# The third layer's scatters of a graph network: one TensorE increment a group, running totals taken from the first convolution, three groups of lag

### What does this kernel compute?

```
def _cgconv(x, src, dst, attr, Wf, bf, Ws, bs):
    z = concatenate([x[dst], x[src], attr], axis=-1)
    m = sigmoid(z @ Wf + bf) * softplus(z @ Ws + bs)
    return segment_sum(m, dst) + x
...
# third layer, h = layernorm(x + two convolutions)
Wh = h @ W + b
row, col = src, dst
sim = cosine(Wh[row], Wh[col])
base = adj_v * softplus(deg_coeff[0] * deg_v + deg_coeff[1]) * (row != col)
prop_pos = segment_sum((base * relu(sim))[:, None] * Wh[col], row)
prop_neg = segment_sum((base * -relu(-sim))[:, None] * Wh[col], row)
out = layernorm(h + scale * (c[0] * prop_pos + c[1] * prop_neg + c[2] * Wh))
```

### Which lines change?

In the first convolution `count` now puts each group's own counts into PSUM, `add_counts` adds them to running totals in SBUF (moved there from the third layer), and one row of the totals ahead of each group is stored to DRAM. In the third layer that row is loaded again beside the buckets' starts, and `rank` adds the two by a matmul over two rows; `count_group`, the third layer's `add_counts` and the semaphores between them are gone. TensorE there signals once a group, at the end of `turn_first`, and VectorE's `place_group` and ScalarE's `fill_put` wait on that signal of the group three later. The turned rows and the turned-back rows have two PSUM banks each. `place_group` runs five groups behind in VectorE's order, ahead of the marks and the scan, where it ran two behind and after them.

```diff
+RANK_LAG = 3
+        totals_d = dram("bucket_totals", [GROUPS, CB])
-        reached = tile(NB, CB)
+        totals = tile(NB, CB)
+        ps_first = (ps_inj, ps_g)
+        ps_back = (ps_gv[:, 0, 0], ps_gv[:, 0, 1])
+        running = (tmp, total)
+        def step_done(engine, h, buf, back=0):
+            engine.wait_ge(s_injt, done(2, h, buf, back - RANK_LAG))
+        def last_steps(h, buf):
+            return isinstance(h, int) and h * NB + buf >= GROUPS - RANK_LAG
...
+                def store_totals(h, buf):
+                    sp.wait_ge(s_run, h * NB + (buf + 1))
+                    load(totals_d[ds(h * NB + buf, 1), :], running[buf % 2][0:1, 0:CB], s_run_st[buf % 2])
+                def load_totals(h, buf):
+                    if not at_start(h):
+                        step_done(sp, h, buf, NB)
+                    load(totals[0:1, buf], totals_d[ds(h * NB + buf, 1), :], s_totals[buf])
...
             def turn_inj(layer, h, buf):
                 pe.wait_ge(s_load[buf], loaded(16, layer, h))
-                pe.wait_ge(s_scan, done(layer, h, buf, 1))
+                first_use = at_start(h) and buf == 0
+                pe.wait_ge(s_scan, done(layer, h, buf, 2 if layer == 2 and not first_use else 1))
+                to = ps_first[buf % 2] if layer == 2 else ps_inj
...
                 def count(h, buf):
                     pe.wait_ge(s_hot, done(0, h, buf))
+                    pe.wait_ge(s_run, h * NB + (buf + 1))
                     for k in range(2):
-                        mm = pe.matmul(ps_pos[:, 0:CB], ones_b[:], hot[:, buf, k * CB:(k + 1) * CB],
-                                       start=at_start(h) and buf + k == 0,
-                                       stop=isinstance(h, int) and (h, buf, k) == (TRIPS - 1, NB - 1, 1))
+                        mm = pe.matmul(ps_pos[:, 0:CB], ones_b[:], hot[:, buf, k * CB:(k + 1) * CB], start=k == 0,
+                                       stop=k == 1)
                     mm.then_inc(s_counted, 1)
...
-            def count_group(h, buf):
-                pe.wait_ge(s_hot, done(1, h, buf))
-                pe.wait_ge(s_reached, done(0, h, buf, 1))
-                for k in range(2):
-                    mm = pe.matmul(ps_counts[buf % 2][:, 0:CB], ones_b[:], hot[:, buf, k * CB:(k + 1) * CB],
-                                   start=k == 0, stop=k == 1)
-                mm.then_inc(s_counted, 1)
             def turn_back(h, buf):
                 pe.wait_ge(s_scan, done(2, h, buf))
-                pe.wait_ge(s_sq, done(0, h, buf, 1))
+                pe.wait_ge(s_sq, done(0, h, buf, 2))
                 for j in range(TILES):
-                    mm = pe.transpose(ps_g[:, j * P:(j + 1) * P], turned(xd_t[:, buf % 2], j), ident[:])
-                mm.then_inc(s_wt, 1)
+                    pe.transpose(ps_back[buf % 2][:, j * P:(j + 1) * P], turned(G[:, buf], j), ident[:])
             def rank(h, buf):
...
-                pe.wait_ge(s_reached, done(0, h, buf))
+                pe.wait_ge(s_hot, done(1, h, buf))
+                pe.wait_ge(s_totals[buf], h * 16 + 16)
                 for k in range(2):
                     pe.wait_ge(s_ranked[k], done(0, h, buf, 2))
                     to = ps_ranks[buf % 2][k][:, 0:CB]
-                    pe.matmul(to, last_row, reached[:, buf], start=True, stop=False)
+                    pe.matmul(to, ones[0:2, :], totals[0:2, buf], start=True, stop=False)
                     if k:
                         pe.matmul(to, ones_b[:], hot[:, buf, 0:CB], start=False, stop=False)
-                    pe.matmul(to, upto[:], hot[:, buf, k * CB:(k + 1) * CB], start=False,
-                              stop=True).then_inc(s_below[k], 1)
-            pipeline(pe, (turn_first, 0), (count_group, 0), (turn_back, 1), (rank, 1))
+                    mm = pe.matmul(to, upto[:], hot[:, buf, k * CB:(k + 1) * CB], start=False, stop=True)
+                if last_steps(h, buf):
+                    mm.then_inc(s_injt, 1)
+            pipeline(pe, (turn_back, RANK_LAG), (rank, RANK_LAG), (turn_first, 0))
...
             def fill_put(h, buf):
-                act.wait_ge(s_wt, done(0, h, buf))
+                step_done(act, h, buf)
                 put_free(act, h, buf)
...
+                def add_counts(h, buf):
+                    dve.wait_ge(s_counted, done(0, h, buf))
+                    dve.wait_ge(s_run, h * NB + (buf + 1))
+                    if buf or not at_start(h):
+                        dve.wait_ge(s_run_st[(buf - 1) % 2], h * (8 * NB) + 16 * ((buf - 1) // 2 + 1))
+                    v.tensor_tensor(running[1 - buf % 2][:, 0:CB], running[buf % 2][:, 0:CB], ps_pos[:, 0:CB],
+                                    ALU.add).then_inc(s_run, 1)
-                pipeline(dve, (carry, 0), (messages, 2), (fold, 1), *([(mark, 1)] if layer == 0 else []))
+                pipeline(dve, (carry, 0), (messages, 2), (fold, 1),
+                         *([(mark, 1), (add_counts, 3)] if layer == 0 else []))
...
             def place_group(h, buf):
+                step_done(dve, h, buf)
                 for k in range(2):
-                    dve.wait_ge(s_below[k], done(0, h, buf))
...
-            pipeline(dve, (mark_group, 0), (carry_group, 1), (add_counts, 1), (place_group, 2), steps=steps, per=2 * NB)
+            pipeline(dve, (place_group, 5), (mark_group, 2), (carry_group, 2), steps=steps, per=2 * NB)
```

More of the change, by code:

```diff
@@ L258, in gnn @@
         ps_ranks = ((ps_pos, ps_out), (ps_gv[:, 1, 0], ps_gv[:, 1, 1]))
-        ps_counts = (ps_gv[:, 0, 0], ps_gv[:, 0, 1])
+        ps_first = (ps_inj, ps_g)
+        ps_back = (ps_gv[:, 0, 0], ps_gv[:, 0, 1])
+        running = (tmp, total)
         s_nodes = sem("x_loaded")
@@ L341, in gnn @@
         s_stored = two("sums_stored")
-        s_wt = sem("wc_turned")
         s_hot = sem("bucket_onehot_ready")
         s_counted = sem("bucket_onehot_used")
-        s_below = two("ranks_ready")
+        s_run = sem("running_totals_ready")
+        s_run_st = two("running_totals_stored")
+        s_starts = sem("bucket_starts_copied")
+        s_totals = each("totals_loaded")
         s_ranked = two("ranks_used")
-        s_reached = sem("running_counts_ready")
         s_pidx = sem("put_idx_ready")
@@ L366, in gnn @@
                   s_mid, s_midsq, s_result, s_injt, s_scan, s_gt, s_xs, s_gates, s_fold, s_soft, s_lns, s_msg,
-                  s_sumt, s_turned, s_sums, s_wt, s_hot, s_counted, *s_below, *s_ranked, s_reached, s_pidx, s_sq, s_norm,
+                  s_sumt, s_turned, s_sums, s_hot, s_counted, *s_ranked, s_pidx, s_sq, s_norm,
                   s_put, s_onehot, s_att, s_atc, s_wr, s_n2, s_nn, s_dotted, s_wm, s_outs, s_hadd]
@@ L566, in _ @@
                 if layer == 2:
-                    pipeline(sp, (load_rows, -2), (load_flags, -1))
+                    sp.wait_ge(s_whc, cdone(0, CP - 1, 1))
+                    for buf in range(NB):
+                        load(totals[1:2, buf], base.rearrange("p c t -> p (c t)")[0:1], s_starts)
+                    pipeline(sp, (load_rows, -2), (load_flags, -1), (load_totals, 0))
                     break
@@ L570, in _ @@
                 load_attr(0, 0)
-                pipeline(sp, (load_rows, -2), (load_ahead, -2), (load_attr, -1), (load_flags, -1), (store_sums, 4))
+                pipeline(sp, (load_rows, -2), (load_ahead, -2), (load_attr, -1), (load_flags, -1), (store_sums, 4),
+                         *([(store_totals, 3)] if layer == 0 else []))
                 for buf in range(2):
@@ L728, in turn_inj @@
                 pe.wait_ge(s_load[buf], loaded(16, layer, h))
-                pe.wait_ge(s_scan, done(layer, h, buf, 1))
+                first_use = at_start(h) and buf == 0
+                pe.wait_ge(s_scan, done(layer, h, buf, 2 if layer == 2 and not first_use else 1))
+                to = ps_first[buf % 2] if layer == 2 else ps_inj
                 for j in range(TILES):
-                    mm = pe.transpose(turned(ps_inj, j), inj[:, buf, j * P:(j + 1) * P], ident[:])
+                    mm = pe.transpose(turned(to, j), inj[:, buf, j * P:(j + 1) * P], ident[:])
                 mm.then_inc(s_injt, 1)
@@ L824, in rank @@
                     pe.wait_ge(s_halves, 2)
-                pe.wait_ge(s_reached, done(0, h, buf))
+                    pe.wait_ge(s_starts, 16 * NB)
+                pe.wait_ge(s_hot, done(1, h, buf))
+                pe.wait_ge(s_totals[buf], h * 16 + 16)
                 for k in range(2):
@@ L976, in fill_put @@
             def fill_put(h, buf):
-                act.wait_ge(s_wt, done(0, h, buf))
+                step_done(act, h, buf)
                 put_free(act, h, buf)
                 cols = ds(h * (NB * SLOTS) + buf * SLOTS, SLOTS)
-                nc.scalar.copy(put[:, buf, :, 0:D], by_node(ps_g))
+                nc.scalar.copy(put[:, buf, :, 0:D], by_node(ps_back[buf % 2]))
                 act.wait_ge(s_norm, done(0, h, buf, 2))
```

(28 more changed lines are left out.)

### Where does the old version spend its time?

One profiled execution on the slowest core, in us unless ns is written; L12 is line 12 of the kernel. 1 busy time (PEld: TensorE's weight loads), 2 busy tenths in 40 slices (PEclk: granted clock), 3 DMA queues, 4 the chain that ended last, 5 costly groups with the idle time before them and its releaser, 6 DMA issues. The chain is left out here.

```text
span 9364.2 us, 104647 instructions
## 1 busy us (share of the span) xinstructions
PE 5664.2 (60%) x23358; PEld 3509.4 (37%) x23359; DVE 4676.2 (50%) x10739; ACT 3129.3 (33%) x6007; POOL 5103.6 (55%) x5308
## 2 busy tenths in 40 slices
PE   0068888888850677777777714333343333499997
PEld 0034334343320333333333312222222222299997
DVE  2545555555542333333333444544555445477777
ACT  0023333333320333333333311101111011299997
POOL 5666666666656666666666566666666666500000
PEclk9987878878775777777777756666666666699998
DMA  8233333333321333333333301111111111122221
GB/s 333 78 94 111 110 108 107 110 110 108 110 72 50 88 103 106 102 104 99 105 104 104 99 27 58 54 53 53 54 54 54 53 54 56 48 60 59 60 60 51
DMA packets 566845, 800.68 MB, mean 86 GB/s; under 512 B 163210, under 2 KB 307466, under 8 KB 566506
## 3 DMA queue, kind: packets, MB, share of 16 engines
q1 hardware_dynamic: 371944, 482.15, 16.8%
q0 software_dynamic: 172640, 195.75, 8.7%
q10 hardware_dynamic: 22178, 121.99, 3.3%
HBM read 497.93 MB, written 301.41 MB: 85 GB/s over the span
## 5 line engine op out<-in xcount | busy, mean ns | idle before, releaser
L699 POOL DMA_INDIRECT rows_by_src_bucket<-arena,put_idx x1568 | 1531.6, 977 | 919.0 <-issue 489.0
L628 POOL DMA_INDIRECT G<-h_rows,src_idx x1568 | 1483.0, 946 | 841.9 <-issue 460.2
L628 POOL DMA_INDIRECT G<-in_x,src_idx x1470 | 1396.1, 950 | 806.7 <-issue 432.1
L731 PE MATMUL ps_two<-ident,inj 128*128 128x128 f32 x2352 | 459.5, 328 | 2271.7 <-DVE xd_t L1170 1041.0
L1170 DVE TENSOR_TENSOR_SCAN xd_t<-same,xd_t,ps_two 128x512 f32<-128x512 bf16 x588 | 749.3, 1274 | 1244.3 <-remote 872.8
L731 PEld LDWEIGHTS ps_two<-ident,inj 128*128 128x128 f32 x2352 | 317.1, 165 | 2419.7 <-issue 1164.5
L749 PE MATMUL ps_gv<-attr,w_attr 65*128 65x512 f32 x1568 | 1101.8, 841 | 195.3 <-issue 103.2
L752 PE MATMUL ps_gv<-arena,w_src 128*128 128x512 f32 x1568 | 1032.5, 795 | 0.0
L933 ACT COPY arena<-ps_out 128x512 f32<-128x512 f32 x392 | 230.6, 588 | 1851.1 <-remote 1421.0
L1234 DVE TENSOR_SCALAR arena<-ps_gv 128x512 f32<-128x512 f32 x392 | 266.8, 681 | 1159.4 <-remote 613.9
L981 ACT COPY arena<-ps_two 128x512 f32<-128x512 f32 x196 | 115.6, 590 | 2176.4 <-remote 1600.3
(11 more groups left out here) (235 smaller groups left out, 9619.4 us busy)
## 6 DMA issues: line engine op xcount, KB each, us to landing
inj<-first_edge_rows SPq DMA_DIRECT2D x588, 256.0 KB
running_sums<-arena SPq DMA_DIRECT2D x392, 256.0 KB
same<-same_dst SPq DMA_DIRECT2D x1176, 64.0 KB
rows_by_src_bucket<-zeros ACTq DMA_DIRECT2D x98, 703.5 KB
first_edge_rows<-zeros ACTq DMA_DIRECT2D x56, 896.0 KB
attr<-in_attr_t SPq DMA_DIRECT2D x392, 128.0 KB
G<-h_rows,src_idx POOLq DMA_INDIRECT x1568
rows_by_src_bucket<-arena,put_idx POOLq DMA_INDIRECT x1568
```

The lines of the kernel that those rows point to most:

```text
L628: pool.indirect_dma_start(out_, None, table_in, bass.IndirectOffsetOnAxis(ap=index, axis=0)).then_inc(s, 16)
L699: pool.indirect_dma_start(bucket_d, bass.IndirectOffsetOnAxis(ap=put_idx[:, buf, k:k + 1], axis=0), put[:, buf, k], None).then_inc(s_added ...
L731: mm = pe.transpose(turned(ps_inj, j), inj[:, buf, j * P:(j + 1) * P], ident[:])
```

### What were the times without the change?

| | us |
|---|---|
| median of 3 runs | 9374.33 (9373.81 to 9385.93) |
| the profiled execution's own time | 9366.15 |
| its span | 9364.2 |
| POOL busy | 5103.6 (55%) |
| PE busy | 5664.2 (60%) |
| DVE busy | 4676.2 (50%) |
| third layer's scatters, first to last start | 5715.9 to 8147.0 |

### What happened to the run time?

The kernel now needs 2.8% more time.

| | us |
|---|---|
| before, median of 8 runs | 9383.43 (9373.81 to 9404.31) |
| after, median of 8 runs | 9645.42 (9631.87 to 9656.31) |
| ratio | 1.0277, 95% interval 1.0266 to 1.0288 |
| span of the profiled execution, before and after | 9364.2 and 9636.4 |

What follows compares the result with a forecast made beforehand. The third layer's scatters were taken to bound the kernel for about 2430 us, with nothing saturated, GpSimd waiting on a round trip. 9374 - 320 (scatters) + 25 (first convolution) = 9079, say 9080 us; 8 chances in 10 between 8970 and 9260.

Steps and rivals of the forecast that it cites:

- the charge for the first convolution: First convolution: 25 us for the addition (about 104 us of VectorE's time), a store a group and a tighter PSUM-bank order.
- the gain in the scatters: Third layer's scatters: 320 us expected, three quarters of 430 us, since four row buffers limit how far ahead it gets.
- The change can win 430 us of waiting: Third layer's scatters: GpSimd's 919 us idle less 489 us plain issue leaves 430 us waiting for rows and positions.
- a round trip at the edge of a trip: Third layer: VectorE's scan and counts idle for issue, then its pick waits for TensorE, over 300 us in one group.
- VectorE needs about 1660 us, under the floor of 2021 us: Third layer's scatters: VectorE's busy 1121 us plus some 540 us of issue stays below GpSimd's floor.
- VectorE's 540 us of issue gaps: Third layer's scatters: VectorE's idle time for issue, 138 + 221 + 154 us and little ones, added to its busy time.
- The floor of 2021 us: Third layer's scatters: GpSimd's 1532 us of scatters plus 489 us of issue, 10.3 us a group against 12.4.
- The strongest way to end slower: Scatters stay at 2430 us, set by pauses and landing; first convolution's addition costs 104 us: 9478 us; slower: 0.09.
- Taking one addition and two matmuls a group off the third layer: Third layer: one 544 ns addition a group off VectorE (104 us in all) and two matmuls off TensorE.

### Why was the prediction wrong?

It forecast 9080 us; the kernel takes 9645 us and is 2.8% slower. Of the 565 us between the two, 215 lie in the charge for the first convolution (25 us forecast, 240 measured) and 311 in the gain in the scatters (320 us forecast, 9 measured). The main cause of the slowdown is in the first convolution: its gathers went from 2202 to 2442 us, 240 of the 272 us between the profiled executions. The running-totals addition closes a circle there. VectorE adds last in a step that waits for TensorE's products, and TensorE's count of the next group waits for that addition in the same step. TensorE's waits at the count went from 44 to 648 us. With the addition moved to the front of VectorE's step, and nothing else, the gathers took 2260 us and the kernel 9440 us against 9411 us for the kernel before on the same chip. What is left includes 170 us in which VectorE waits for the stores of the totals, which were not tried alone.

Point by point:

- **"I charge 25 us" for the first convolution: the step that failed first.** It was mis-sized by a factor of ten. It named a tighter order around one PSUM bank but gave it no price of its own: it asked whether VectorE had room, and not who waits for whom. Room there was: making the addition twice took 9438 us, as much as making it once (9440 us). The price was in the order, which busy time does not show. The diff showed it: `count` waits for `s_run` up to the group before, the pipeline puts `add_counts` last, three behind, and `count` is two behind.
- **"The change can win 430 us of waiting", of which three quarters were expected: the waits were of that size (413 us for VectorE and ScalarE before, 456 us after), but the step from them to the chain failed.** The prediction took them for a round trip at the edge of a trip, which a lag of three groups would cover, and read VectorE's 302 us ahead of its pick of positions as a wait for TensorE, where the profile puts 264 us down to "remote". GpSimd's own runs of scatters make them. While it issues scatters back to back, 1.28 us apart, TensorE's signals to the other engines come late, half of them by more than 9.58 us in the kernel after, half of the late ones 4.65 to 5.02 us after GpSimd has stopped, and VectorE's register instructions take 0.70 us where they take 0.06 us otherwise. At nearly each of GpSimd's 49 long waits a signal was held for some 30 us, until GpSimd had scattered all four row buffers. No store of rows covers a signal that is held until the store is empty; the lag only made most runs 32 scatters long where they were 24. With a fill of 0.2 us that GpSimd waits for after every second scatter, the kernel before took 9242 us against 9363 us, and its stage 2319 us against 2431 us; the changed kernel with the same fills had a stage of 2317 us. So the lag, the banks and the single signal a group were worth 2 us with the pauses and 9 us without.
- **"VectorE needs about 1660 us, under the floor of 2021 us" took VectorE's 540 us of issue gaps for a constant.** They were a symptom of GpSimd's runs of scatters: with the pauses in the kernel before, the 138 us ahead of the marks and the 221 us ahead of the scan fell to 0.
- **The floor of 2021 us, 1568 scatters at their distance in the trace, was never reached.** The best stage with all scatters took 2317 us, 1.48 us from one to the next. The mean distance is not what decides: it was 1.55 us without the pauses, in unbroken runs at 1.28 us with long waits between them. How long a run may be, and how short a pause, was not tried.
- **The strongest way to end slower was half right:** it had the stage stay at 2430 us because pauses, and not the chain, set the waits. It put the loss at the addition's own 104 us, and that time by itself cost nothing.
- Taking one addition and two matmuls a group off the third layer was right as a count and moved nothing. TensorE's busy time in the stage even rose from 926 to 1227 us: the granted clock was 0.50 in the whole stage, the 1.2 GHz level, where its mean was 0.66 before, and the matmul over two rows took 936 ns, where the one it replaces took 669 ns in its largest group. This cost nothing that shows: with the pauses the stage took 2317 us at 0.50 in the changed kernel and 2319 us at 0.68 in the kernel before.

The Trainium skill, in TensorE: Matmul & The Clock Gate, section The cost: per-tile semaphore tail, gives some 26 ns for each increment that TensorE makes. By that figure, dropping four increments a group is worth an estimated 20 us in 196 groups. No run here shows so small a time, as the ends of matmuls in the trace are modelled (with pauses the signals' median delay against them is 0.01 us). In unbroken runs of scatters the delay is hundreds of times the 26 ns and is not a matter of their number: one signal a group in the kernel after was later in the median (9.58 us) than in the kernel before (6.87 us), which had more of them.

What stays open is which path is shared. The Trainium skill, in DMA: Bandwidth & Descriptors, section Why a DMA increments its semaphore by 16 and not by 1, says that a DMA issued from GpSimd makes 16 separate increments, so a group's eight scatters make 128. That agrees with the trace, which has 16 packets of 4 bytes for each scatter (25088 for 1568), and would make these increments a candidate beside the writing of descriptors. The trace speaks against the increments: of those it kept, the last after a run of scatters is recorded 2.0 us after the last scatter's start in the median of 49 runs and at 2.3 us at the latest, and TensorE's signal at 5.8 us. It kept only one in eight, and no run changed the increments alone, so which path is shared stays open.

### What carries over to other kernels?

Before moving an accumulation into another stage, write down for one step of each engine which wait it makes and where in the other's step that is released; two in-order engines that each release the other at the end of a step take turns, whatever their busy shares (240 us here, 182 us back by moving one stage in the order). When an engine "waits" and another's instructions stretch while GpSimd issues DMAs back to back, test the unbroken runs of issues first: a pause of 0.2 us after every second DMA is a few lines and gave 122 us, where three groups of lag gave 9 us in the stage.

### What did the runs show of the hardware that was not expected?

- Scatters from GpSimd 1.28 us apart, more than seven in a row, slow engines that have nothing to do with them. VectorE's register instructions, 0.06 us otherwise, took 0.70 us (in the changed kernel none of 658 up to the seventh scatter, 316 of 329 from the 20th on), and TensorE's signals arrived up to 30 us late, the latest 4.5 to 5.1 us after the last scatter. With a pause after every second scatter no instruction of VectorE's sequencer was slow in the changed kernel and two were in the kernel before, and none of the 45 signals that the trace kept in the changed kernel and of 143 in the kernel before was over 3 us late.
- The scatters' own packets are not late: the last ended 1.8 us after its scatter's start also at the end of a run of 32.
- More GpSimd work made the stage shorter: 156 us of fills took 105 us off it in the changed kernel and 112 us off it in the kernel before.
- The profile calls such a late signal "remote" (691 us before one VectorE group in the scatter stage) or "issue", and so points away from TensorE's line, which it shows as done. Three engines that start within 0.15 us of each other, two of them after 12 and 25 us of idle time, are the sign that all of them waited for signals that came late together.
- In the convolutions GpSimd's gathers are 1.25 us apart in a burst, and signals were late as well: half of 137 that the trace kept in the second convolution of the kernel after by more than 6.8 us. A pause there was not tried.
